# Unsplit fp32 products, transposed scores, and attention and feed-forward by batch

**Profile.** How to read it: one execution, slowest core, us unless ns; L and a number is a source line. 1 busy time by engine, 2 the same in 40 slices (tenths; PEclk the granted TensorE clock), 3 DMA queues, 4 the chain that set the end, 5 groups by cost and what they waited for, 6 DMA issues and landing times.

```text
span 489.4 us, 6687 instructions
## 1 busy us (share of the span) xinstructions
PE 446.1 (91%) x2492; PEld 380.0 (78%) x2492; DVE 266.8 (55%) x481; ACT 365.7 (75%) x545; POOL 227.4 (46%) x131
## 2 busy tenths in 40 slices
PE   4996998988999979999989999979768999999897
PEld 4975886877887868888878888867657888888675
DVE  4545534666665665566666556667754534542523
ACT  5419978899986888877898968897529999999200
POOL 0001023656842656643485544392418565865530
PEclk9997997999999998999999999999999999999989
DMA  7881061250530260160170060160315989783302
GB/s 225 280 169 36 1 193 32 100 175 1 172 71 1 77 199 1 52 191 0 45 232 16 2 194 0 66 190 5 129 31 181 230 269 264 243 195 136 129 2 86
DMA packets 14320, 56.53 MB, mean 116 GB/s; under 512 B 2000, under 2 KB 4048, under 8 KB 14288
## 3 DMA queue, kind: packets, MB, share of 16 engines
q1 hardware_dynamic: 12272, 45.10, 30.4%
q10 hardware_dynamic: 2016, 11.01, 7.3%
HBM read 44.04 MB, written 12.06 MB: 115 GB/s over the span
## 4 chain that ended last, share of the span: by engine, by line
PE 62%; ACT 13%; DMA 8%; DVE 6%; issue 4%; POOL 3%; SPq 2%; ACTq 0%; DVEq 0%; POOLq 0%
PE bank L366 19%; PE bank L368 18%; PE bank L367 18%; PE bank L457 7%; ACT code_in L553 5%; DMA wq_raw<-in_wq_t 4%; ACT prob L613 3%; DMA ffn_weights<-scale_in 2%; ACT probT_hi L600 1%; POOL scale_in L788 1%; POOL wf_lo L803 1%; DMA wo_raw<-in_wo_t 1%; DVE probT_lo L741 1%; SPq L314 1%; DMA ctx_raw<-in_ctx_t 1%
## 5 line engine op out<-in xcount | busy, mean ns | idle before, releaser
L553 ACT ACTIVATE code_in<-code_in 128x1536 f32<-128x1536 f32 (+1 forms) x112 | 166.0, 1486 | 1.0
L809 POOL TENSOR_TENSOR prob<-prob,rinv 128x768 f32<-128x768 f32 x64 | 93.7, 1467 | 72.2 <-DVE rinv L727 72.0
L741 DVE TENSOR_TENSOR probT_lo<-bank,probT_hi 128x384 fp32r<-128x384 f32 x128 | 65.0, 549 | 34.3 <-ACT probT_hi L600 34.3
L457 PE MATMUL bank<-ident,prob 128*128 128x128 f32 x384 | 55.9, 281 | 16.5 <-DVE probT_lo L741 15.6
L600 ACT CAST probT_hi<-bank 128x384 fp32r<-128x384 f32 x128 | 54.8, 483 | 20.2 <-PE bank L457 20.2
L803 POOL TENSOR_TENSOR wf_lo<-wf_raw,wf_hi 128x1536 fp32r<-128x1536 f32 x14 | 49.6, 3541 | 41.7 <-ACT wf_hi L578 41.7
L788 POOL TENSOR_TENSOR scale_in<-code_in,scale_in 128x1536 f32<-128x1536 f32 x14 | 50.1, 3579 | 34.4 <-ACT code_in L553 34.4
L733 DVE TENSOR_REDUCE negmax<-bank 128x1 f32<-128x768 f32 x64 | 60.9, 951 | 3.1 <-PE bank L368 2.7
L613 ACT ACTIVATE prob<-bank,negmax 128x768 f32<-128x768 f32 x64 | 58.0, 906 | 4.3 <-DVE negmax L733 3.9
L457 PEld LDWEIGHTS bank<-ident,prob 128*128 128x128 f32 x384 | 42.3, 141 | 23.5 <-issue 17.5
L366 PE MATMUL bank<-probT_hi,v 128*96 128x256 f32 x192 | 56.6, 295 | 1.1 <-DVE probT_lo L741 1.1
(11 more groups left out here) (99 smaller groups left out, 930.4 us busy)
## 6 DMA issues: line engine op xcount, KB each, us to landing
code_in<-in_codes SPq DMA_DIRECT2D x14, 768.0 KB, 5.6
scale_in<-in_absmax SPq DMA_DIRECT2D x28, 384.0 KB, 5.7
ffn_weights<-scale_in SPq DMA_DIRECT2D x14, 768.0 KB, 4.0
wf_raw<-ffn_weights ACTq DMA_DIRECT2D x14, 768.0 KB, 4.9
wq_raw<-in_wq_t SPq DMA_DIRECT2D x16, 192.0 KB, 2.4
wo_raw<-in_wo_t SPq DMA_DIRECT2D x4, 768.0 KB, 5.4
ctx_raw<-in_ctx_t SPq DMA_DIRECT2D x8, 256.0 KB, 4.9
wkv_raw<-in_wkv_t SPq DMA_DIRECT2D x4, 384.0 KB, 4.2
```

The source lines that it names most:

```text
L457: mm = pe.transpose(bank[:, 4 + k, bass.ts(j, P)], prob[:, t % 3, bass.ts(3 * k + j, P)], ident[:, :])
L553: act.activation(src.bitcast(F32), src if j == 0 else src.bitcast(F32), ACT.Prelu, bias=bias, scale=scale, alpha=alpha).then_inc(bent, 1)
L741: dve.tensor_tensor(lo, src, f32(hi), ALU.subtract).then_inc(pt_lo, 1)
L809: pool.tensor_tensor(prob[:, (it - 1) % 3, :], prob[:, (it - 1) % 3, :], rinv[:, it - 1:it].to_broadcast([P, KEYS]), ALU.mult).then_inc(no ...
```

**Timings so far.**

| what | value |
|---|---|
| median of 3 runs | 492.56 us (487.78 to 494.29) |
| the profiled execution | 491.32 us, span 489.4 us |
| mean granted TensorE clock | 0.979 of full speed |
| busy: PE (TensorE matmul) | 446.1 us, 91% of the span, 2492 matmuls |
| busy: PEld (weight load) | 380.0 us, 78% |
| busy: ACT (ScalarE) | 365.7 us, 75%; of it dequantising 166.0 us in 112 steps |
| busy: DVE (VectorE) | 266.8 us, 55% |
| busy: POOL (GpSimd) | 227.4 us, 46% |
| chain that ended last | PE 62%, ACT 13%, DMA 8%, DVE 6%, issue 4%, POOL 3% |

**Computes.**

```python
def attention(latents, context, Wq, Wk, Wv, Wo):
    hidden = concatenate([context, latents], axis=1)      # 768 keys a batch
    q, k, v = latents @ Wq.T, hidden @ Wk.T, hidden @ Wv.T
    scores = einsum('bkgqd,bksd->bkgqs', q, k) / sqrt(96)
    return einsum('bkgqs,bksd->bkgqd', softmax(scores), v) @ Wo.T
def ffn(x):                                               # M = 1792
    Wg, Wu, Wd = (NF4_CODE[codes] * absmax_of_block_of_64 for each)
    return (silu(x @ Wg.T) * (x @ Wu.T)) @ Wd.T
x = x + tanh(g_xattn) * attention(layernorm(x), ctx, Wq, Wk, Wv, Wo)
x = x + tanh(g_ffn) * ffn(layernorm(x))
```

**Change tried.** All products but those for the maxima become one plain fp32 matmul; the splitting copies and subtractions go. The maxima come from a separate fp32r product of rounded queries and keys ("leading scores"), in blocks of two heads and 256 queries. The scores are computed again in fp32 with keys as output partitions; the negative maximum enters as row 97 of the queries, against a row of ones in the keys, so the exponential's output feeds the values product without a transpose. A column of ones in v gives the softmax sums as output row 97; these go by DMA to [128, 4], are inverted, and come back broadcast through device memory. Four heads of queries are projected as three units of 128 columns. Attention runs batch by batch in 16 blocks of three positions, the feed-forward in 28 stages (batch by 14 chunks), and the weights stay in SBUF for both batches. Batch 1's projections of x and context become items within the attention of batch 0.

```diff
-            def three(o, a, b, first, last):
-                pe.matmul(o, a[0], b[0], start=first, stop=False)
-                pe.matmul(o, a[0], b[1], start=False, stop=False)
-                return pe.matmul(o, a[1], b[0], start=False, stop=last)
...
+        xT = sb(fixed, "xT", [P, DC, ROWS], F32)
+        qT = sb(fixed, "qT", [HD + 1, 2 * G, SEQ], F32)
+        qT_hi = sb(fixed, "qT_hi", [HD, 2 * G, SEQ], F32R)
+            kT_hi[b] = sb(att, f"kT_hi_{b}", [HD, KV, KEYS], F32R)
+            kT[b] = sb(att, f"kT_{b}", [HD + 1, KV, KEYS], F32)
+            v[b] = sb(att, f"v_{b}", [P, KT, KV, HD + 1], F32)
+        wf = sb(ffn, "wf", [P, MT, FW], F32)
...
+                elif kind == "q":
+                    for c in range(DC):
+                        mm = pe.matmul(o[:, 0:SEQ], wq[:, i % WQ_RING, c, :], xT[:, c, bass.ts(b, SEQ)], start=c == 0,
+                                       stop=c == DC - 1)
+                elif kind == "wo":
+                    for c in range(OC):
+                        mm = pe.matmul(o, oT[:, n % 2, c, bass.ts(r, P)], wo[:, n % 2, c, :], start=c == 0,
+                                       stop=c == OC - 1)
...
+            def leading_scores(n, t):
+                q = queries(n, qT_hi, ALL).rearrange("d (p t) -> d p t", t=TILES)[:, :, t]
+                for o, keys in ((bank[:, 4, :], slice(0, 512)), (bank[:, 5, 0:KEYS - 512], slice(512, KEYS))):
+                    mm = pe.matmul(o, q, kT_hi[b][:, g, keys], start=True, stop=True)
+            def scores(k):
+                for a in range(2):
+                    mm = pe.matmul(bank[:, 2 * (k % 2) + a, :], kT[b][:, g, bass.ts(2 * c + a, P)], queries(n, qT, ALL),
+                                   start=True, stop=True)
+            def values(k):
+                for a in range(2):
+                    t = 2 * c + a
+                    mm = pe.matmul(bank[0:HD + 1, 6, :], v[b][:, t, g, :], prob[:, k % RING, a, :], start=t == 0,
+                                   stop=t == KT - 1)
+            def gate_up(s):
+                for part, done in ((0, g_done), (1, u_done)):
+                    for c in range(DC):
+                        mm = pe.matmul(o, wf[:, m, bass.ts(DC * part + c, P)], xT[:, c, bass.ts(b, SEQ)], start=c == 0,
+                                       stop=c == DC - 1)
+            def down(s):
+                for r in range(BR):
+                    mm = pe.matmul(bank[:, 2 * (1 - b) + r, :], hT[:, s % 2, bass.ts(r, P)], wf[:, m, 2 * D:FW],
+                                   start=m == 0, stop=m == MT - 1)
...
+            for k in range(POSITIONS):
+                if s < 0:
+                    scores(k)
+                else:
+                    gate_up(s)
+                items(k, 0)
+                if tiles:
+                    leading_scores(following, tiles[0])
+                if 0 <= k - LAG < NCH:
+                    values(k - LAG)
+                if tiles:
+                    leading_scores(following, tiles[1])
+                items(k, 1)
+                if s >= 1:
+                    down(s - 1)
...
+                    act.activation(prob[:, k % RING], bank[:, bass.ts(k % 2, 2), :], ACT.Exp, scale=SCALE
+                                   ).then_inc(exp_done, 1)
```

More of the change, by code:

```diff
@@ L9 @@
 B, CTX, SEQ = 2, 512, 256
+BR = RT // B
+CT, XT = CTX // P, SEQ // P
 KEYS = CTX + SEQ
@@ L17 @@
 EPS = 1e-5
-TILES = H * RT
+TILES = 4
+BLOCKS = KV * B * 2
+KC = 3
+NCH = BLOCKS * KC
+RING, LAG = 4, 2
 FW = 3 * D
 OC = G * HD // P
+GROUPS = B * KV
+PERIOD = 2 * KC
+NQ = GROUPS * OC
+QU = KV * OC
+WQ_RING = 4
 F32 = mybir.dt.float32
@@ L48, in nf4_kinks, with block_of, at_block @@
     return chain
[L51 to L70, removed]
+def block_of(n):
+    return n // (2 * KV), n // 2 % KV, n % 2
+UNITS = [("v", t, t) for t in range(CT)] + [("k", j, CT + j) for j in range(OC)]
+UNITS += [("x", 0, 7), ("x", 1, 0), ("kx", 0, 1), ("kx", 1, 2), ("kx", 2, 3), ("vx", 0, 4), ("vx", 1, 5),
+          ("q", 0, 6), ("q", 1, 7), ("q", 2, 0)]
+LEAD_UNITS = [("v", CT, 1), ("v", CT + 1, 2), ("v", CT + 2, 3), ("v", CT + 3, 6)]
+FIRST = CT + OC
+NU = len(UNITS) + len(LEAD_UNITS)
+Q_AT = {q: PERIOD * (q // OC - 1) + q % OC - (q // OC > 1) for q in range(OC, NQ)}
+ITEMS = [(at, 0, "q", q) for q, at in Q_AT.items()]
+ITEMS += [(0, 1, "x", 2), (1, 1, "x", 3), (3, 0, "k", OC), (4, 0, "k", OC + 1), (5, 0, "k", OC + 2),
+          (6, 1, "kx", OC), (7, 1, "kx", OC + 1), (9, 0, "vx", 2), (10, 0, "vx", 3), (15, 0, "kx", OC + 2)]
+ITEMS += [(PERIOD * n + 11 + r, 1 if r else 0, "wo", BR * n + r) for n in range(GROUPS) for r in range(BR)]
+ITEMS += [(32, 0, "x2", 0), (34, 0, "x2", 1), (57, 0, "x2", 2), (59, 0, "x2", 3)]
+ITEMS.sort()
+ITEM = {item[2:]: n for n, item in enumerate(ITEMS)}
+LEADS = [(Q_AT[OC * n + OC - 1] + 1, "q", n) for n in range(1, GROUPS)]
+LEADS += [(16 + g // 2, "k", g) for g in range(KV)]
+LEADS.sort()
+LEAD = {lead[1:]: n + 4 for n, lead in enumerate(LEADS)}
+STAGES = 2 * MT
+POSITIONS = NCH + STAGES
+MAX_AT = {0: (0, 1), 1: (2, 3), 2: ()}
+COPY_AT, RECIP_AT, NORM_AT, MOVE_AT = KC - 1 + LAG, KC + LAG, KC + 1 + LAG, KC + 2 + LAG
+def at_block(k, lead):
+    n, rest = divmod(k - lead, KC)
+    return n if not rest and 0 <= n < BLOCKS else None
 KINKS = 8
@@ L76, with dequant_places @@
 STEP_AT = {step: k for k, step in enumerate(STEPS)}
[L78 to L98, removed]
+UNIT_STEPS = {u: 1 for u in range(NU - 9, NU - 1)}
+ATT_STEPS = [2] * 24 + [2, 2, 1] * 8 + [3] * 6
+def dequant_places():
+    places = [(("unit", u), UNIT_STEPS.get(u, 0)) for u in range(NU)]
+    places += [(k, n) for k, n in enumerate(ATT_STEPS)]
+    made, done, n = {}, {}, 0
     for place, k in places:
@@ L101, in dequant_places, with flamingo_block @@
         n += len(made[place])
+        for step in made[place]:
+            if STEPS[step][1] == KINKS - 1:
+                done[STEPS[step][0]] = -1 if isinstance(place, tuple) else place
     assert n == len(STEPS)
-    return made
-def flamingo_block(nc, x, ctx_t, wkv_t, wq_t, wo_t, codes, absmax, g_xattn, g_ffn, weights, out):
-    chain = nf4_kinks()
[L108 to L114, removed]
+    return made, done
+MADE, DONE_AT = dequant_places()
+WF_FREE = [19] * 4 + [NCH // B + LAG] * 6 + [NCH] * (MT - 10)
+WF_LOAD = [max(DONE_AT[m] + 3, WF_FREE[m]) for m in range(MT)]
+def flamingo_block(nc, x, ctx_t, wkv_t, wq_t, wo_t, codes, absmax, g_xattn, g_ffn, weights, sums, out):
+    chain = nf4_kinks()
     with ExitStack() as ctx:
@@ L118, in sem @@
             return ctx.enter_context(nc.semaphore(name))
-        fixed, att_kv, early, att, ffn = (ExitStack() for _ in range(5))
+        fixed, att, ffn = (ExitStack() for _ in range(3))
         def sb(stack, name, shape, dt):
@@ L139, in flamingo_block @@
         gate_tanh = sb(fixed, "gate_tanh", [P, 2], F32)
[L140 to L144, removed]
+        negmax = sb(fixed, "negmax", [P, 2, TILES], F32)
+        den = sb(fixed, "den", [P, 2, TILES], F32)
+        rden = sb(fixed, "rden", [P, 2, TILES], F32)
@@ L155, in flamingo_block @@
[L155 to L163, removed]
@@ new lines, in flamingo_block @@
+        sg = sb(fixed, "sg", [P, 2, SEQ], F32)
+        hT = sb(fixed, "hT", [P, 2, SEQ], F32)
+        wkv = sb(att, "wkv", [P, DC, 2 * KV * HD], F32)
+        ctxT = sb(att, "ctxT", [P, DC, B * CTX], F32)
+        kT, kT_hi, v = [None] * B, [None] * B, [None] * B
+        for b in range(B):
+            kT_hi[b] = sb(att, f"kT_hi_{b}", [HD, KV, KEYS], F32R)
+            kT[b] = sb(att, f"kT_{b}", [HD + 1, KV, KEYS], F32)
+            v[b] = sb(att, f"v_{b}", [P, KT, KV, HD + 1], F32)
+        att.close()
@@ L200, in flamingo_block @@
[L200 to L203, removed]
+        x_in = [sem(f"x_in{b}") for b in range(B)]
+        g_in = sem("g_in")
+        wkv_in = [sem(f"wkv_in{c}") for c in range(DC)]
+        ctx_in = [sem(f"ctx_in{i}") for i in range(B * DC)]
@@ new lines, in flamingo_block @@
+        wq_in = [sem(f"wq_in{i}") for i in range(WQ_RING)]
+        wf_in = [sem(f"wf_in{m}") for m in range(MT)]
+        wo_in, code_at, scale_at, w_stored, row_in, den_in, sums_out, rB_in = [
+            [sem(f"{n}{i}") for i in range(2)]
+            for n in ("wo_in", "code_at", "scale_at", "w_stored", "row_in", "den_in", "sums_out", "rB_in")]
+        o3_moved, out_done = sem("o3_moved"), sem("out_done")
+        ident_done, ones_done = sem("ident_done"), sem("ones_done")
+        zero_done, tanh_done = sem("zero_done"), sem("tanh_done")
@@ L219, in flamingo_block @@
[L219 to L258, removed]
-            j, cols = h % G, slice(r * P, (r + 2) * P)
-            if j < OC:
-                return [(oT[0][0:HD, j, cols], oT[1][0:HD, j, cols], bank[0:HD, 6, 0:2 * P])]
-            return [(oT[0][HD:P, c, cols], oT[1][HD:P, c, cols], bank[bass.ts(c, P - HD), 6, 0:2 * P])
-                    for c in range(OC)]
@@ new lines, in value_place, with queries, up_bank, downs_to @@
+        def value_place(kind, t):
```

(284 more changed lines are left out.)

589 lines of the change are left out of this document (187 added, 402 removed).

**Predicted.** TensorE was taken as the bound: 451 to 490 us of plain products, 22 of maxima and 3 of transposes make 476 to 515; about 25 for the rest gives 501 to 540. Predicted 510 us, range 484 to 542.

**After the run.** Slower: a run takes 15.6% more time than it did.

The kernel after takes 568.96 us, median of 4 runs (565.33 to 570.48), against 492.32 us before (487.78 to 494.29): ratio 1.1561, 95% interval 1.1463 to 1.1659. It is slower by some 77 us; 510 us had been forecast, with a range to 542.

What follows compares the result with a forecast made beforehand.

Steps and rivals of the forecast that it cites:

- TensorE's work: TensorE after the change: plain products 451 to 490 us, maxima 22 and transposes 3, needing 476 to 515 us.
- Direction and main cause: Whole kernel, bounded by TensorE: slower by over 2% with chance 0.63, plain fp32 at 1.67 to 1.81 ns a column.
- the lower end: TensorE's plain products at 1.67 ns a column, four fp32r columns at best speed; the likelier end of 501 to 540 us.
- The best way to the other side: Plain products on TensorE at 1.36 ns a column, about 417 us in all; faster by over 2% had chance 0.15.
- Earlier start, batch by batch, and weights prepared ahead should cut the 70 us to about 25: Time outside TensorE's estimated stream: from some 70 us before to about 25 after, making 501 to 540 us.
- the 70 us: Kernel before: start, end, waits and a lower clock, some 70 us of 489 us.
- TensorE's estimated stream: Kernel before: 835,584 fp32r columns (379 us) and 416 transposes (40 us), in all about 419 of 489 us.
- Relief of the other engines worth little: Splitting leaves ScalarE, VectorE and GpSimd; ScalarE's dequantising stays but falls well under TensorE's load; no size in us given.

**Why the prediction was right on TensorE's work and wrong on the time.**

**Direction and main cause: right.** The forecast was slower, since the work of TensorE, which bounded the kernel, grows when three fp32r parts become one plain fp32 product. The main cause of the 77 us is that form. A plain product costs 1.68 ns a column (two records of 0.43 us for 512 columns), the three parts 1.36 ns. Put alone into the kernel before, the plain form made it 59 us slower (551.8 against 492.6 us, TensorE busy 446.1 to 521.9 us). In the new order, with every product but the maxima reading two fixed tiles, three parts took 506.9 and the plain form 567.3 us, 60 us apart. With the output projections four positions later it was 465.8 us for three parts on fixed tiles and 528.8 us for the plain form on true operands, 63 us apart.

**TensorE's work: right, at the lower end of the estimate.** It had been bounded between 1.67 and 1.81 ns a column, with the lower end called likelier. At 1.68 ns the 270,336 plain columns are 454 us, with 22 us of fp32r maxima and 3 us of transposes 479 us; 476 to 515 us had been said. The reason given for the lower end, that the pace of the split products may hold something of their weight loads, was tested by no run. The best way to the other side, a plain product that costs no more than three parts, did not occur.

**The step that failed: "Earlier start, batch by batch, and weights prepared ahead should cut the 70 us to about 25".** Those 70 us were the span before that is not TensorE's estimated stream. After, that rest is 563.5 less 479, 84 us. It was not cut; it grew. 59.4 us of it are idle time and the other 25 us lie inside busy time, where the lower clock and the latency ahead of each gap are counted. The output projection's 96 records alone, 694 ns in the mean where the values product of the same width has 592, hold some 10 us of these.

The largest single piece is 38.4 us in which the output projection waited for a chain of small transfers that brings the reciprocal softmax sums back as a broadcast tile. The prediction had not put that chain in the sum at all. In the profile a 2 KB link of it took 10.63 us behind five transfers of 768 KB, TensorE stood still for 12.8 us, and its granted clock went to 0.50, the 1.2 GHz level. The Trainium skill, page "TensorE: Matmul & The Clock Gate", Part 1, names the same two levels, 1.2 GHz when idle and 2.4 GHz when busy; the 0.50 in the hole and 1.00 in the feed-forward agree. The output projections moved four positions later removed this wait, brought the clock from 0.958 to 0.984 and the time to 528.8 us: the chain and the clock loss behind it cost 40 us, which is what separates the measured 569 us from the forecast range.

The gains named were oversized as well: with this wait gone the rest was still 528.7 less 479, some 50 us, twice the 25 us forecast. The start, for one, came little earlier: TensorE waited 4.8 us for its first operands, and 6.6 us before.

**Relief of the other engines worth little: right.** ScalarE went from 365.7 to 234.7 us busy, VectorE from 266.8 to 164.0, GpSimd from 227.4 to 73.6, and the kernel got slower. With three parts on fixed tiles and the later output projections, so without the two costs, the new order took 24.7 us less than before. The columns and transposes alone give an estimate of 26 us less (393 against 419 us), so no gain is left that the relief would have to explain.

**What the count left out.** The count of columns gives 86 us between plain and three parts (270,336 times 0.32 ns), and the runs gave 60 to 63. With the output projections later, busy time differed by 77.7 us (498.7 and 421.0) and idle time by 12.4 us the other way (30.0 and 42.4): a shorter stream uncovers waits that a longer one hides. The kernel before with plain products showed the same, 75.8 us more busy and 17.0 us less idle. So a sixth to a fifth of a cost on TensorE was paid out of idle time. Some 4 us more are the price of narrow products: at 256 columns an fp32r part takes 0.12 us, so three cost 1.41 ns a column and not 1.36 (an estimate for the 88,064 such columns). The rest between 86 and 77.7 us stays open.

**The sum as measured.** With three fp32r parts on fixed operands and the later output projections, the new order takes 465.8 us, about 25 us less than before on the same chip: transposes gone, queries packed, no splitting (which a real three-part kernel would have to put back). The plain form adds 63 us, the chain of transfers 40 us: 569 us. These are steps from run to run, so they add up of themselves; taken in the other order they are 41 us for the chain and 62 us for the form.

**What to carry to other kernels.**

Where TensorE is the bound, count columns times the price of one product form before removing parts: here one plain fp32 product costs 1.24 times three fp32r parts (1.68 against 1.36 ns a column), and freeing three other engines did not pay for that. A chain of small dependent transfers beside a bulk load needs slack for the slow case (10 us for 2 KB here), not for the usual one (2.8 us); moving its consumer later in the order is a few changed numbers and gave back 40 us. An idle hole on TensorE cost its length and then a slow stretch behind it (here 12.8 us, then 4.4 us for work that takes 2.6).

**What the runs showed of the hardware that was not expected.**

- A plain fp32 product is two matmul records, each 0.43 us for 512 columns, and keeps that pace at 256 columns (0.22 us), while a single fp32r part takes 0.23 and 0.12 us. So a plain product costs 3.6 to 3.7 fp32r parts and not four.
- A transfer of 2 KB (the reciprocal sums to device memory) took 1.4 us at best, 2.8 us in the median and 10.6 us when five transfers of 768 KB had been issued ahead of it on the same queue. With all large transfers of the feed-forward weights issued by ScalarE it still took up to 8.6 us, and another one of 2 KB took 6.9 us with nothing large ahead of it on its own queue, while ScalarE's four loads of 768 KB were under way.
